# Cross attention and a one-bit FFN on 8 cores: the wide loads held back until Wk has landed, and warming products of zeros

**Profile.** The page is one execution under the profiler, slowest core; times in us unless marked ns, Lnnn a source line. Parts: engine busy times, 40 slices in busy tenths (PEclk is TensorE's granted clock), DMA queues, the critical chain, the costliest instruction groups (busy, mean ns, idle before and its releaser), DMA issues.

```text
span 81.2 us, 1257 instructions; the slowest of 8 cores (79.2 to 81.2 us)
## 1 busy us (share of the span) xinstructions
PE 73.9 (91%) x352; PEld 53.0 (65%) x352; DVE 58.4 (72%) x142; ACT 55.6 (68%) x65; POOL 6.2 (8%) x17
## 2 busy tenths in 40 slices
PE   2972998999999989999999999999999999999940
PEld 2931654498998836845755655748778887888810
DVE  0000033999799999997899799997889999934080
ACT  0700012899999999999799967999999968222000
POOL 4000000362233011000000000000000000000000
PEclk9999569999999999999999999999999999999999
DMA  0899999999999999998920078920000000000025
GB/s 0 243 195 242 331 296 339 347 375 339 327 319 347 335 375 335 302 311 294 323 109 8 0 282 238 399 113 0 0 0 8 0 0 0 4 0 0 0 84 174
DMA packets 3174, 15.02 MB, mean 185 GB/s; under 512 B 352, under 2 KB 1120, under 8 KB 1632
## 3 DMA queue, kind: packets, MB, share of 16 engines
q1 hardware_dynamic: 2880, 14.55, 54.7%
q10 hardware_dynamic: 288, 0.39, 1.9%
HBM read 14.42 MB, written 0.52 MB: 184 GB/s over the span
## 4 chain that ended last, share of the span: by engine, by line
PE 68%; ACT 15%; DMA 7%; DVE 3%; issue 1%; DVEq 1%; ACTq 1%
PE bank L365 37%; PE bank L392 19%; DMA wqb<-wq_b 7%; ACT sign L503 7%; ACT sign L513 5%; PE bank L378 4%; PE bank L291 3%; DVE nmax L629 3%; PE bank L300 2%; PE bank L286 2%; ACT pt L522 1%; ACT probs L518 1%; DVEq L68 1%; ACT qt L543 1%; PE bank L345 1%
## 5 line engine op out<-in xcount | busy, mean ns | idle before, releaser
L503 ACT ACTIVATE sign<-raw 128x2048 fp32r<-128x2048 f32 x12 | 22.7, 1915 | 0.1
L365 PE MATMUL bank<-sign,in_lo 128*128 128x512 f32 x64 | 18.3, 421 | 0.0
L365 PE MATMUL bank<-sign,in_hi 128*128 128x512 bf16 x64 | 16.0, 388 | 0.4 <-ACT in_hi L526 0.4
L365 PEld LDWEIGHTS bank<-sign,in_lo 128*128 128x128 f32 x64 | 11.8, 188 | 3.2
L365 PEld LDWEIGHTS bank<-sign,in_hi 128*128 128x128 f16 x64 | 5.6, 96 | 8.2 <-issue 2.2
L603 DVE TENSOR_REDUCE abs_sums<-raw 128x1 f32<-128x2048 f32 x4 | 9.1, 2276 | 0.0
L392 PE MATMUL bank<-sign,hid_lo 128*128 128x512 f32 x32 | 8.9, 408 | 0.0
L392 PE MATMUL bank<-sign,hid_hi 128*128 128x512 f32 x32 | 8.6, 401 | 0.0
L282 PE MATMUL bank<-warm 128*128 128x128 f32 x38 | 6.9, 331 | 1.5 <-DVE warm L789 1.5
L791 DVE TENSOR_SCALAR kt<-bank,wkb 128x512 f32<-128x512 f32 x1 | 0.8, 752 | 9.9 <-PE bank L286 9.9
L513 ACT ACTIVATE sign<-raw 128x2048 fp32r<-128x2048 f32 x4 | 7.7, 1922 | 0.0
(11 more groups left out here) (72 smaller groups left out, 94.1 us busy)
## 6 DMA issues: line engine op xcount, KB each, us to landing
raw<-w_t SPq DMA_DIRECT2D x12, 1024.0 KB, 13.0
xt<-x_t SPq DMA_DIRECT2D x1, 512.0 KB, 7.3
xs<-x_rows SPq DMA_DIRECT2D x1, 512.0 KB, 8.5
out<-xs SPq DMA_DIRECT2D x4, 128.0 KB, 1.8
ctxt<-ctx_t ACTq DMA_DIRECT2D x1, 256.0 KB, 3.3
ctxt<-ctx_t SPq DMA_DIRECT2D x1, 256.0 KB, 5.9
wkb<-wk_b SPq DMA_DIRECT2D x1, 128.5 KB, 3.1
wqb<-wq_b ACTq DMA_DIRECT2D x1, 128.5 KB, 6.1
```

The costliest lines, as they stand in the source:

```text
L365: mm = nc.tensor.matmul(PROJ_BANK[(u, y)][:], (in_hi, in_lo)[part][:, t, k, :], upper_halves(signs) if part == HI else signs, start=(k == ...
L503: nc.scalar.activation(sign[j][:], raw[j % RING][:], ACT.Sign)._wait_ge(raw_loaded[j % RING], 16 * (j // RING + 1)).then_inc(signed[j], 1)
```

**Old kernel.**

| what | value |
|---|---|
| time, median of 2 runs | 83.46 us (82.78 to 84.14) |
| the profiled execution's own time | 82.79 us |
| its span, slowest core (7) | 81.2 us |
| spans of the cores 0 to 7 | 80.1, 79.2, 80.1, 79.5, 79.7, 79.7, 79.8, 81.2 us |
| mean granted TensorE clock, core 7 | 0.979 (core 4: 0.995, the others 1.000) |
| busy, core 7: PE, DVE, ACT | 73.9, 58.4, 55.6 us |
| chain of waits, core 7 | PE 68%, ACT 15%, DMA 7% (Wq), DVE 3% |
| DMA | 15.02 MB |

**Reference program.**

```python
# attention over the context's own positions; x (normalised) is mixed by it
query = ctx @ Wq.T + bq            # Wq, Wk: 128 x 256
key   = ctx @ Wk.T + bk
attention = softmax(query @ key.T)  # 512 x 512 per batch
x = x + layernorm(x) @ attention
# FFN, F = 2048: weights are sign(w) * mean(abs(w)); inputs are rounded to 8 bits by groups of 64
h = silu(bitlinear(layernorm(x), w1)) * bitlinear(layernorm(x), w2)
x = x + bitlinear(h, w3)
```

**Modification.** SyncE waits for Wk's landing before it issues xt, xs and the weight blocks. The warming operand is filled with zeros instead of ones, for all warming products. Three warming products are added behind the first block of the keys, and one behind the first block of the queries.

```diff
@@ SyncE
                 sp.dma_start(raw[j % RING][:], w_in[j]).then_inc(raw_loaded[j % RING], 16)
 
+
+            sp.wait_ge(wk_loaded, 16)
             sp.dma_start(xt[:], xt_in).then_inc(xt_loaded, 16)
             sp.dma_start(xs[:], x_in).then_inc(x_loaded, 16)
             load_weights(0)
@@ TensorE
             pe.wait_ge(wk_loaded, 16)
             take_keys(0)
+            keep_warm(3, bank[7])
             pe.wait_ge(wq_loaded, 16)
             take_queries(0, 0)
             take_queries(0, 1)
+            keep_warm(1, bank[7])
             take_keys(1)
             take_queries(1, 0)
             take_queries(1, 1)
@@ VectorE
-            nc.vector.memset(warm[:], 1.0).then_inc(warm_ready, 1)
+            nc.vector.memset(warm[:], 0.0).then_inc(warm_ready, 1)
```

**After the run.** Run time went down by 2.2%.

The changed kernel took 81.27 us (median of 11 runs), the kernel before, timed beside it, 83.18 us (10 runs). The ratio is 0.978, with a 95% interval from 0.975 to 0.981: 2.2% faster, and the interval reaches to just under 2%.

What follows compares the result with a forecast made beforehand. Bound by the chain from Wq's landing through queries, keys, energies, softmax and sign passes to the first projection. Core 0, slowest at 79.7 after gaining 0.4, plus 1.6 makes 81.3; 81.5 us said for half-speed products, range 80.4 to 83.0.

Steps and rivals of the forecast that it cites:

- the larger chance: For the whole kernel: faster by over 2% at 0.52, against 0.42 for within 2%.
- was to gain 2.8 us: Core 7, up to the first energy: 1.3 from earlier queries, less 0.2, plus 1.7 from the clock; span 78.4 us.
- Another core was then to be the slowest: Core 0: gains 0.6 at the queries, less 0.2 for the fourth product, so 0.4, to a span of 79.7 us.
- The 0.2 us added for products at half clock on core 0: Behind core 0's first keys: three products may run at half speed, so 81.5 us was said instead of 81.3.
- Behind the first energy the span was to move one for one: Behind the front the chain is almost all TensorE, so a shift of the front should reach the end.
- The landing of Wq: Ahead of the queries: Wq lands at 5 to 6 us; queries then wait for keys(0) and three products instead.
- core 0's queries wait until 7.7 us: Core 0's queries start at 6.9 + 0.8 = 7.7 us instead of 8.26, behind keys(0) and three products.
- The wide loads were to start 2 us later: Wide loads held back: start some 2 us later, but should still land ahead of their users.
- the way to a slower kernel: Zeros don't hold the clock up: 84.9 us, over 85.1 with a late weight block; slower by over 2%: 0.06.
- its two terms: On every core, queries and keys at half rate (1.7 us) and energies at half rate too (1.97 more).
- the drop: Core 7 idled 2.08 us before its queries, then had clock 0.65; first query to first energy: 1.7 us to gain.
- core 0's keys at half speed: Core 0's keys(0) ran at half speed, so its queries were put at 7.7 us, 0.6 less than before.

**Why the prediction was right.**

The time was forecast at 81.5 us, in a range from 80.4 to 83.0, and came out at 81.27. That the change is a gain is clear of the noise; whether it is one of over 2%, to which the forecast gave the larger chance, the interval (1.9 to 2.5%) does not quite decide. Step by step:

- The slowest core of the profile before, core 7, was to gain 2.8 us because its queries start sooner and its clock no longer falls. It gained 2.5 (81.2 to 78.7 us). In the profile before it idled for 2.08 us ahead of the queries and then had a granted clock of 0.65 up to the energies; after, the clock is full and queries to energies take 3.3 us instead of 4.7.
- Another core was then to be the slowest, at 79.7 us. It was core 2, at 79.8, and core 0, for which the sum had been made, came to 79.5. To count from the second slowest core was right in kind, and lucky in its number: in the one profile read, the second slowest stood at 80.1 us, while over 19 executions of the kernel before it has a median of 81.1. Had the change only cured the one slowest core, most executions would have ended near there. The 0.2 us added for products at half clock on core 0 was not needed: they took 0.83 us, at full clock.
- Behind the first energy the span was to move one for one. It did: span less start of the first energy is 68.7 to 68.9 us on all eight cores, before and after.
- The landing of Wq was the term that was mis-sized. It was estimated at 5 to 6 us, with 770 KB beside it (640.5 KB: the 770 hold Wq too), so that the queries would no longer wait for it. With the wide loads held, Wq took a median of 5.3 us from issue to landing against 6.1 before; issued at 1.5 us, it lands at about 6.8 instead of 7.6. Cores 0, 2 and 3 still waited 0.4 to 1.2 us for it behind the three products. The error was hidden on the slower core by a second one: the forecast had core 0's queries wait until 7.7 us for keys at half speed (2.05 us) and the products, but the keys took 1.56 us this time, and it was Wq that released the queries, at 7.43. Loads of one queue bear on those of the other here: Wq, on ScalarE's queue, landed 0.8 us sooner (at the median) when SyncE's loads were held back; it took 5.45 us with the hold alone, and 6.2 us with the four products alone and the loads not held. On core 2 before, the packets of SyncE's queue (14.55 MB) took 54.4% and those of ScalarE's (0.39 MB) 1.9% of the span of the same 16 DMA engines.
- The wide loads were to start 2 us later and still land in time. They started 1.8 to 3.0 us later, and xs landed from 1.6 us sooner to 2.5 us later, by core. Waits for a weight block appeared on two cores, 0.5 us on core 4 and 0.4 us on core 7, the two that finished first; the stretch behind the first energy did not grow by them.
- That products of zeros might not hold the clock was the way to a slower kernel (its sum, with 1.7 and 1.97 us added, comes to 85.0 us and not 84.9). Of its two terms the runs show the first, and not from zeros: with Wq issued late, core 4 needed 4.98 us from first query to first energy instead of 3.05. The second, energies at half rate, no run shows: they took 3.67 us on 77 of the 80 cores of the ten profiles, 17 of the 20 that had dropped among them, and at most 3.99 us (core 1 with Wq late and 14 products). The way itself did not come about: with the change whole but for ones in place of zeros, the kernel took 81.22 us, against 81.27. With the zeros alone it took as long as before, ratio 1.000 (0.995 to 1.005), though 14 of 40 cores dropped there, against 20 of 152.
- The forecast took the drop (a granted clock that falls to half behind an idle time) for a matter of core 7. Which core drops changes from execution to execution. In 19 executions of the kernel before, 20 of 152 cores dropped, 32 more ended at 80.5 us or later, and no execution was free of both; after the change, none of 80 cores did either (over all executions on record: 82 of 224 before, 3 of 96 after). The forecast had also seen core 0's keys at half speed without asking how far that can reach: on the worst cores read it lasts through the queries (2.05 us instead of 1.10 for their first four instructions on core 1 with zeros alone).

The main cause of the measured 1.9 us is that the slowest of the eight cores is no longer one that does keys and queries at half the clock: the slowest core went from a median of 81.5 to 79.7 us (1.8 less), the median core only from 79.7 to 79.2 (0.5 less). Some 1.3 of the 1.8 us is thus the distance between the slowest core and the median one. Two kinds of core made up that distance, and they are not equally well explained.

The cores that drop are the part that is shown. Busy time ahead of the queries keeps the clock, by two runs that leave the landing of Wq as it was. With the four products alone, the loads not held, the kernel took 82.18 us, ratio 0.980 (0.968 to 0.992), and no core dropped (0 of 24). And with Wq issued late, so that it took 10 us to land, the kernel took 90.93 us with an idle TensorE (28 of 32 cores dropped) and 89.06 us with 36 products in that wait (0 of 32): 1.9 us for the clock alone. But drops set only 0.4 us of the slowest core's 81.5 in the kernel before: with the dropped cores of each of the 19 executions set aside, the slowest of the rest still has a median of 81.1 us.

The larger part is the other cores at 80.5 us or more. Of six that could be read, five were at half clock from the start on and through the first keys (2.04 to 2.05 us instead of 1.10), three of them into the queries (2.04 to 2.05 us instead of 1.10) and the second keys (1.76 to 1.91 us instead of 1.02) as well, and on the sixth Wq had landed late; that the rest were like the five is inferred. They became fewer mainly where the wide loads are held: over all executions on record, but three at 89 us and more, 6 of 168 cores in the kernels that hold them, 71 of 360 in those that don't. Part of that is only that their queries start earlier, so that the same delay ends below 80.5 us. Six products without the hold left 7 of 32 such cores, and three of four executions at 83.2 to 83.7 us, though no core dropped.

Either half of the change removes the drops. The products fill the idle time; the held loads shorten it on most cores (under 0.6 us on five of eight in its profile, 1.3 to 1.6 us on three, none of which dropped). With the hold alone the kernel took 81.3 us, ratio 0.965 (0.951 to 0.979), and its median core was the fastest, at 78.95 us. Its interval overlaps that of hold and products together with ones (0.962 to 0.979), so which of the two is better, and whether the products add anything to the hold, stays open. Two of its five executions had a core at 80.9 or 81.0 us, against two of twelve with the whole change and none of four with its twin of ones; these counts are too small to tell them apart. What makes a core come up late was not settled either; four such cores of the profiles had waited 0.4 to 0.6 us for the context between the first warming products and the keys, but one had not, and a core of the changed kernel that had waited 0.7 us did its keys at full clock.

**What to carry to other kernels.**

Where the time is that of the slowest of several cores, look at the distance between the slowest and the median core over several executions first: here it was 1.8 us (81.5 against 79.7), and 1.3 of it went with a change to the first 12 us. Set the cores that stand out apart by kind before you put a price on one of them: here those with a drop of the clock accounted for only 0.4 us. A wait for a small load ahead of the first matmuls can be shortened, by holding wide loads back, or filled with products, but count them at half clock: six of them cost 2.7 us instead of 1.5 on a core that was still at half speed (core 1 of the kernel with six products). And a small load that the chain waits for is best issued ahead of the wide ones: 128.5 KB issued behind them took 9.7 to 10.7 us here (Wq late, no products), and 5.8 to 6.7 us ahead of them (the kernel before).

**What the runs showed of the hardware.**

- Matmuls near the start took up to twice their later time under a granted clock of 1.00. Core 1 of the kernel with zeros alone had 1.00 from 8.1 to 10.5 us, while matmuls that take 1.02 us elsewhere took 1.91, as they did under 0.50 on core 3 of the same execution. The five cores read that came up late carry 0.999 or 1.000 in the list of cores; their durations and spans tell.
- Which core drops or comes up late changes from execution to execution of one kernel; the spans of one core, core 5 of the kernel before, went from 78.8 to 82.1 us in 19 executions. Within one execution the cores differ too: the first keys, the same two instructions on each core, took 1.05 to 2.05 us over the eight cores in the profile of the kernel before. What sets it, no run here shows.
- Filling the operand of warming products with zeros or ones made no difference to the time (1.000, 0.995 to 1.005). With the whole change none of 96 cores dropped with zeros in the products and none of 32 with ones; but with the loads held and no products none of 40 dropped either, so that whether products of zeros hold the clock by themselves was not shown. Without products in the wait, more cores dropped with zeros (14 of 40, against 20 of 152), which is not explained.
- A granted clock fell behind an idle time as short as 1.4 us (core 3 of the kernel with zeros alone: 0.50 from 9 to 10 us), and stayed at 1.00 behind 1.7 us (core 1 of the kernel before, 7.4 to 10.4 us).
- On core 4 the same 128.5 KB took 6.1 us to land when issued at 1.5 us, ahead of the wide loads (the kernel before), and 10.4 us when issued at 4.9 us, behind them (Wq late, no products), although it stood on another queue than they did.
